# Row maximum as a bias of four short exponentials, in place of a subtraction by VectorE, in the attention over 128 keys; new orders in stages 1 and 2

**Profile.** The page is one execution under the profiler, slowest core; times in us unless marked ns, Lnnn a source line. Parts: engine busy times, 40 slices in busy tenths (PEclk is TensorE's granted clock), DMA queues, the critical chain, the costliest instruction groups (busy, mean ns, idle before and its releaser), DMA issues.

```text
span 1698.9 us, 46753 instructions
## 1 busy us (share of the span) xinstructions
PE 1376.5 (81%) x19192; PEld 1120.8 (66%) x19192; DVE 1166.6 (69%) x3279; ACT 872.7 (51%) x2058; POOL 642.1 (38%) x912
## 2 busy tenths in 40 slices
PE   6899999999859988988989899898997739998000
PEld 5788787888737766766767667676675528887000
DVE  4777887778666888877878787888887631100565
ACT  3556555665425765556566565665666514444000
POOL 6415335243052245433443525535223220000885
PEclk8899999999979999999999999999999959999555
DMA  9932221211110011000010100101000026665232
GB/s 342 381 99 73 66 69 59 87 58 40 61 50 8 9 27 38 25 22 13 24 33 12 40 11 24 36 12 30 21 8 27 14 93 202 202 202 154 62 90 71
DMA packets 114293, 123.04 MB, mean 72 GB/s; under 512 B 21920, under 2 KB 87456, under 8 KB 113824
## 3 DMA queue, kind: packets, MB, share of 16 engines
q1 hardware_dynamic: 107936, 107.46, 19.6%
q0 software_dynamic: 6144, 12.60, 2.6%
HBM read 65.49 MB, written 54.53 MB: 71 GB/s over the span
## 4 chain that ended last, share of the span: by engine, by line
PE 53%; DVE 24%; POOL 8%; ACT 7%; issue 5%; DMA 1%; SPq 1%; DVEq 0%; POOLq 0%; ACTq 0%
PE bank L1847 6%; PE bank L1714 5%; DVE P L1492 4%; PE bank L2101 4%; DVE gs L1491 4%; PE bank L2094 3%; POOL P L1046 3%; PE bank L1726 3%; PE bank L1699 3%; PE bank L1896 2%; PE bank L1970 2%; PE bank L1885 2%; PE bank L1935 2%; PE bank L1892 2%; PE bank L1908 2%
## 5 line engine op out<-in xcount | busy, mean ns | idle before, releaser
L1166 ACT ACTIVATE P<-P 128x512 f32<-128x512 f32 x256 | 160.1, 630 | 99.9 <-DVE P L1492 98.5
L1491 DVE TENSOR_REDUCE gs<-bank 128x8 f32<-128x512 f32 (+1 forms) x256 | 174.5, 682 | 43.2 <-PE bank L1699 21.3
L1714 PE MATMUL bank<-const,P 128*128 128x128 f32 x1152 | 177.2, 284 | 29.4 <-ACT P L1166 20.8
L1492 DVE TENSOR_TENSOR P<-bank,gs 128x512 f32<-128x512 f32 x256 | 177.1, 692 | 8.8
L1714 PEld LDWEIGHTS bank<-const,P 128*128 128x128 f32 x1152 | 130.5, 143 | 70.0 <-ACT P L1166 42.1
L1847 PE MATMUL bank<-XT,wb 128*128 128x256 f32 x512 | 138.2, 397 | 3.1 <-ACT PT L1077 1.2
L1046 POOL DMA_INDIRECT P<-rows_x,places x64 | 64.6, 1009 | 200.9 <-DMA rows_x<-R 183.4
L1172 ACT ACTIVATE PT<-bank 128x512 f32<-128x512 f32 x192 | 109.7, 594 | 51.1 <-PE bank L1714 49.8
L1649 DVE TENSOR_TENSOR R<-bank,Q 128x256 f32<-128x256 f32 x40 | 17.0, 425 | 164.0 <-PE bank L2101 164.0
L989 POOL TENSOR_TENSOR P<-P,gs 128x512 f32<-128x512 f32 x64 | 66.0, 1046 | 155.4 <-DVE gs L1528 154.9
L1263 ACT ACTIVATE PT<-bank,Q 128x256 f32<-128x256 f32 x160 | 67.4, 471 | 84.7 <-PE bank L2094 84.4
(11 more groups left out here) (264 smaller groups left out, 3564.5 us busy)
## 6 DMA issues: line engine op xcount, KB each, us to landing
Q<-in_wm SPq DMA_DIRECT2D x40, 578.0 KB, 3.8
rows_x<-blank SPq DMA_DIRECT2D x4, 4864.0 KB, 33.7
y_mid<-PT SPq DMA_DIRECT2D x16, 512.0 KB, 2.8
y_mid<-D SPq DMA_DIRECT2D x16, 512.0 KB, 2.8
X<-rows_x SPq DMA_DIRECT2D x40, 128.0 KB, 2.2
rows_x<-R SPq DMA_DIRECT2D x40, 128.0 KB, 2.6
wb<-in_wb SPq DMA_DIRECT2D x1, 4228.0 KB, 15.3
V<-in_ctxT SPq DMA_DIRECT2D x32, 128.0 KB, 3.0
```

Source lines behind the costliest of these rows:

```text
L1166: act.activation(P[s][:, i, :], P[s][:, i, :], ACT.Exp, scale=scale).then_inc(p.of(s), 1)
L1491: st2(dve.tensor_reduce(mx, v, AX.X, ALU.max))
L1492: dve.tensor_tensor(P[s][:, i, :].rearrange("p (g m) -> p g m", m=width), v, each(mx, width), ALU.subtract).then_inc(s_sub.of(s), 1)
L1714: last = pe.transpose(tile(banks[s][i], t), tile(P[s][:, i, :], t), ident)
```

**Starting point.**

| what | before |
|---|---|
| median of three runs | 1700.76 us (1695.51 to 1703.92) |
| profiled execution, its own time | 1700.69 us |
| span of its trace | 1698.9 us |
| TensorE matmul busy | 1376.5 us, 81% |
| VectorE busy | 1166.6 us, 69% |
| ScalarE busy | 872.7 us, 51% |
| GpSimd busy | 642.1 us, 38% |
| chain that ended last: TensorE / VectorE / GpSimd / ScalarE | 53% / 24% / 8% / 7% |

**Task.**

```
def _L1_xattn_ref(x, context, w_qkv, w_proj, b_proj):
    scale = D ** (-0.5)                            # D = 8
    ...
    k = jnp.concatenate([extra_k, k], axis=2)      # 64 + 64 keys
    v = jnp.concatenate([extra_v, v], axis=2)
    attn = jnp.einsum('bhnd,bhmd->bhnm', q * scale, k).astype(jnp.float32)
    attn = jax.nn.softmax(attn, axis=-1).astype(dtype)
    out = jnp.einsum('bhnm,bhmd->bhnd', attn, v)
    ...
    return out @ w_proj.T + b_proj
```

**Modification.** The four columns of the constant `quad`, which spread the queries over four groups of heads, now hold minus one over the square root of 8 where they held one. The scores in PSUM are so the negated, scaled ones. In the attention over 128 keys VectorE takes the minimum of each row (the negated maximum) and writes no subtraction; ScalarE reads the bank itself and exponentiates it in four instructions of 128 columns, each with its own per-partition bias. The attention over 64 keys in the sixth layer keeps its subtraction, with a minimum and a scale of -1. The tables of order for SyncE, GpSimd, ScalarE, VectorE and TensorE in stages 1 and 2 are all new; those of the later stages are not touched. The steps of stage 1 themselves are as before.

```diff
 ORDERS = dict(
-    sp1=(0, 2, 1, 2, 0, 1, 2, 2, 3, 2, 0, 2, 1, 1, 0, 1, 2, 1, 1, 2, 3, 1, 2, 2, 1, 1, 3, 1, 2, 1, 3, 1, 4, 2, 3, 1,
+    sp1=(0, 2, 1, 2, 0, 1, 2, 2, 3, 2, 1, 1, 0, 3, 2, 1, 1, 2, 2, 1, 1, 1, 3, 1, 2, 1, 4, 2, 3, 1, 2, 1, 3, 2, 4, 1,
...
+            def exps_of_negated(n, s, stage, use):
+                for i in range(BANKS):
+                    yield part_of(stage, i)
+                    act.wait_ge(b_s_sub.of(s), b_s_sub.at(n, s, i + 1, use=use))
+                    for g in range(4):
+                        ins = act.activation(P[s][:, i, 128 * g:128 * g + 128], banks[s][i][:, 128 * g:128 * g + 128], ACT.Exp,
+                                             bias=gs[s][:, 0, 4 * i + g:4 * i + g + 1], scale=-1.0)
+                    ins.then_inc(b_p.of(s), 1)
...
                 for u in range(TB):
-                    yield from exps(n, s, f"cs{u}", b_s_sub, b_p, 2 + u, 8 ** -0.5)
+                    yield from exps_of_negated(n, s, f"cs{u}", 2 + u)
...
                 for jh in range(2):
-                    yield from exps(n, s, f"fs{jh}", b_s_sub, b_p, 6 + jh, 8 ** -0.5)
+                    yield from exps(n, s, f"fs{jh}", b_s_sub, b_p, 6 + jh, -1.0)
...
-            def subtract_max(n, s, stage, s_ps, s_sub, use, width):
+            def least_of_negated(n, s, stage, use):
+                for i in range(BANKS):
+                    yield part_of(stage, i)
+                    dve.wait_ge(b_s_ps.of(s), b_s_ps.at(n, s, i + 1, use=use))
+                    dve.tensor_reduce(gs[s][:, 0, 4 * i:4 * i + 4], banks[s][i][:, :].rearrange("p (g m) -> p g m", m=128), AX.X,
+                                      ALU.min).then_inc(b_s_sub.of(s), 1)
+
+            def subtract_max(n, s, stage, s_ps, s_sub, use, width, most=ALU.max):
...
-                    st2(dve.tensor_reduce(mx, v, AX.X, ALU.max))
+                    st2(dve.tensor_reduce(mx, v, AX.X, most))
                     dve.tensor_tensor(P[s][:, i, :].rearrange("p (g m) -> p g m", m=width), v,
                                       each(mx, width), ALU.subtract).then_inc(s_sub.of(s), 1)
...
-                        yield from subtract_max(n, s, f"cs{u}", b_s_ps, b_s_sub, 2 + u, 128)
+                        yield from least_of_negated(n, s, f"cs{u}", 2 + u)
...
-                    yield from subtract_max(n, s, f"fs{jh}", b_s_ps, b_s_sub, 6 + jh, SEQ)
+                    yield from subtract_max(n, s, f"fs{jh}", b_s_ps, b_s_sub, 6 + jh, SEQ, ALU.min)
...
-            (p[:, None] // 16) % 2 == np.arange(2), (p[:, None] // 32) % 2 == np.arange(2), (p[:, None] // 8) % 4 == np.arange(4),
+            (p[:, None] // 16) % 2 == np.arange(2), (p[:, None] // 32) % 2 == np.arange(2), -(8 ** -0.5) * ((p[:, None] // 8) % 4 == np.arange(4)),
```

More of the change, by code:

```diff
@@ L122 @@
 ORDERS = dict(
-    sp1=(0, 2, 1, 2, 0, 1, 2, 2, 3, 2, 0, 2, 1, 1, 0, 1, 2, 1, 1, 2, 3, 1, 2, 2, 1, 1, 3, 1, 2, 1, 3, 1, 4, 2, 3, 1,
[3 rows of a table removed]
-    pool1=(0, 3, 1, 1, 0, 1, 1, 1, 2, 2, 3, 1, 0, 1, 3, 1, 0, 1, 1, 1, 2, 1, 1, 1, 2, 1, 3, 1, 1, 1, 3, 1, 1, 1, 2, 1,
[5 rows of a table removed]
-    act1=(0, 4, 1, 3, 0, 1, 2, 3, 3, 1, 0, 1, 3, 2, 1, 1, 0, 2, 2, 1, 0, 4, 1, 1, 3, 1, 0, 1, 2, 1, 0, 1, 1, 2, 3, 1,
[20 rows of a table removed]
-    dve1=(0, 7, 1, 2, 2, 1, 0, 1, 2, 1, 3, 1, 0, 1, 3, 1, 1, 1, 0, 1, 1, 2, 2, 1, 1, 1, 2, 2, 3, 1, 1, 1, 0, 1, 2, 1,
[20 rows of a table removed]
-    pe1=(0, 6, 1, 1, 0, 2, 2, 1, 1, 3, 3, 1, 2, 2, 1, 1, 2, 1, 3, 3, 2, 1, 0, 1, 3, 1, 0, 1, 1, 3, 2, 1, 0, 1, 2, 2,
[25 rows of a table removed]
@@ L201 @@
-    sp2=(0, 1, 1, 1, 0, 1, 2, 1, 1, 1, 3, 1, 0, 2, 1, 2, 2, 2, 3, 1, 2, 1, 4, 1, 3, 2, 5, 1, 4, 1, 5, 1, 4, 2, 6, 1,
-         5, 1, 7, 1, 5, 1, 6, 1, 7, 1, 6, 1, 8, 1, 6, 1, 9, 1, 7, 2, 8, 1, 9, 1, 8, 1, 10, 1, 8, 1, 11, 1, 9, 2, 10,
-         1, 11, 1, 10, 1, 12, 1, 10, 1, 13, 1, 11, 2, 12, 1, 13, 1, 14, 1, 12, 1, 15, 1, 13, 1, 14, 1, 15, 1, 14, 1,
-         15, 1),
-    pool2=(0, 1, 1, 1, 0, 1, 2, 1, 0, 1, 1, 1, 3, 1, 1, 1, 2, 1, 0, 2, 2, 1, 3, 1, 1, 1, 3, 1, 1, 1, 0, 3, 1, 1, 0, 1,
[9 rows of a table removed]
-    act2=(0, 7, 1, 4, 0, 1, 1, 2, 0, 1, 1, 1, 0, 1, 2, 1, 0, 3, 1, 1, 2, 1, 1, 1, 2, 3, 1, 1, 0, 2, 1, 3, 0, 4, 1, 1,
[39 rows of a table removed]
@@ L255 @@
-    dve2=(0, 2, 1, 1, 0, 2, 1, 1, 2, 1, 0, 2, 1, 2, 0, 4, 2, 1, 1, 2, 3, 1, 1, 3, 3, 1, 1, 1, 0, 1, 2, 2, 0, 4, 1, 1,
[31 rows of a table removed]
-    pe2=(0, 10, 1, 1, 0, 1, 1, 4, 0, 4, 1, 6, 0, 1, 2, 1, 0, 1, 1, 4, 0, 4, 2, 4, 0, 2, 2, 2, 1, 1, 0, 4, 1, 1, 0, 1,
[54 rows of a table removed]
+    sp1=(0, 2, 1, 2, 0, 1, 2, 2, 3, 2, 1, 1, 0, 3, 2, 1, 1, 2, 2, 1, 1, 1, 3, 1, 2, 1, 4, 2, 3, 1, 2, 1, 3, 2, 4, 1,
[3 rows of a table added]
+    pool1=(0, 4, 1, 2, 2, 2, 3, 2, 0, 1, 1, 2, 0, 1, 2, 1, 1, 1, 2, 1, 1, 1, 3, 2, 2, 2, 0, 1, 3, 2, 1, 1, 2, 1, 4, 4,
[4 rows of a table added]
+    act1=(0, 4, 1, 3, 2, 1, 0, 1, 2, 2, 3, 3, 1, 1, 0, 3, 1, 1, 2, 1, 0, 1, 3, 1, 0, 1, 1, 1, 0, 2, 1, 1, 2, 1, 0, 1,
[21 rows of a table added]
@@ new lines @@
+    dve1=(0, 7, 1, 1, 0, 1, 1, 1, 2, 1, 3, 1, 2, 1, 0, 1, 3, 1, 1, 3, 0, 1, 2, 1, 1, 1, 3, 1, 1, 1, 2, 2, 3, 1, 1, 1,
[20 rows of a table added]
+    pe1=(0, 8, 1, 1, 2, 2, 1, 1, 2, 1, 1, 1, 3, 1, 1, 1, 2, 1, 3, 2, 1, 1, 3, 1, 2, 1, 0, 1, 3, 1, 1, 1, 0, 1, 1, 2,
[28 rows of a table added]
+    sp2=(0, 1, 1, 1, 0, 1, 2, 1, 1, 1, 3, 1, 0, 2, 1, 2, 2, 1, 3, 1, 2, 2, 4, 1, 3, 2, 5, 1, 4, 1, 6, 1, 5, 1, 7, 1,
+         4, 2, 5, 2, 6, 1, 7, 1, 6, 2, 8, 1, 7, 2, 9, 1, 8, 1, 10, 1, 9, 1, 11, 1, 8, 2, 9, 2, 10, 1, 11, 1, 10, 2,
+         12, 1, 11, 2, 13, 1, 12, 1, 14, 1, 13, 1, 15, 1, 12, 1, 13, 1, 14, 1, 15, 1, 14, 1, 15, 1),
@@ L342 @@
+    pool2=(0, 1, 1, 1, 0, 1, 2, 1, 1, 1, 0, 1, 3, 1, 2, 1, 1, 1, 0, 2, 2, 1, 3, 1, 1, 2, 3, 1, 0, 3, 1, 2, 0, 1, 2, 2,
[10 rows of a table added]
+    act2=(0, 7, 1, 3, 0, 1, 1, 3, 0, 1, 1, 1, 0, 2, 2, 1, 0, 2, 1, 1, 2, 2, 1, 1, 2, 2, 1, 1, 2, 1, 0, 1, 2, 1, 0, 1,
[40 rows of a table added]
+    dve2=(0, 2, 1, 1, 0, 2, 1, 1, 2, 1, 0, 3, 1, 2, 0, 2, 1, 1, 0, 1, 1, 1, 2, 1, 3, 1, 1, 3, 3, 1, 2, 2, 1, 1, 0, 1,
[31 rows of a table added]
+    pe2=(0, 10, 1, 1, 0, 1, 1, 2, 0, 4, 1, 8, 0, 1, 1, 1, 2, 1, 0, 1, 1, 3, 0, 4, 2, 3, 0, 1, 2, 1, 0, 1, 2, 4, 0, 1,
[55 rows of a table added]
     sp3=(0, 2, 1, 2, 2, 2, 3, 2, 0, 1, 4, 2, 1, 1, 5, 2, 2, 1, 6, 2, 3, 1, 7, 2, 4, 1, 8, 2, 5, 1, 9, 2, 6, 1, 10, 2,
```

**Outcome.** The kernel now needs 2.4% less time.

| | before | after |
|---|---|---|
| median | 1702.17 us (1695.51 to 1703.92, 4 runs) | 1660.34 us (1658.57 to 1664.18, 4 runs) |
| span of the trace | 1698.9 us | 1656.8 us |
| stage 2, first combine of VectorE to the experts' first matmul | 481.0 to 1397.5 us | 482.6 to 1355.5 us |
| TensorE / VectorE / ScalarE busy | 81 / 69 / 51% | 82 / 65 / 56% |

The ratio is 0.9764, 95% interval 0.9732 to 0.9797: the kernel is 2.4% faster. All of the 42 us lies in stage 2. These are the two steps that bound it, from the views of the combine's line and of the first expert matmul's line, kernel before and then after (shortest, median and longest duration in ns, start of the first and of the last; in all such lines PE is TensorE, PEld its weight loads, DVE VectorE, ACT ScalarE and POOL GpSimd).

A forecast was written before the change was run, and what follows sets the result against it. Stage 2, about 820 us, was taken as bound by TensorE and VectorE together. About 22 us of TensorE's idle time won, with stage 1's new orders at zero, gave 1678 us, range 1640 to 1712 us.

The forecast's parts named there:

- The load on each engine: Stage 2: VectorE loses 128 subtractions, 88.6 us (about 83% to 72% busy); ScalarE gains 60 to 107 us, ending at 68 to 74%.
- ScalarE's idle time: Stage 2: said to be mostly waits for the subtraction (98.5 us) and to take the added exponential work.
- The path of one bank hardly changes: Stage 2: reduce, subtract, exponential 2.00 us before; reduce and four exponentials 1.78 to 2.15 us after.
- A quarter of TensorE's 90 us of waits: Stage 2: a quarter of TensorE's 90 us idle time is won, about 22 us; TensorE's own work stays.
- The orders: Stage 1: new orders, with no step changed, taken as zero, within 15 us.
- the relief of VectorE: Stage 2: VectorE's projections and normalizations stand behind fewer subtractions, 88.6 us less, so the win is in queueing.
- The other side: Stage 2: longer exponentials delay ScalarE's copies that TensorE awaits; a fifth of 107 us on the path gives 1722 us.

**Why the prediction was right in its sign and short in its size.**

The forecast was 1678 us, 22 us less than before, and 1660.3 us was measured, 42 us less, inside the range of 1640 to 1712 us.

The main cause of the measured gain: the change takes 85 us of work off VectorE in stage 2, and the new orders of stage 2 let the other engines use the time. Both are needed. With the old orders the edited code took 1713.7 us (0.7% slower than before), and with the new orders the unedited code took 1720.8 us (1.2% slower). An idle subtraction put back on VectorE behind each minimum of the changed kernel, whose result nobody reads, made it 1724.1 us, about the time of the unedited code in those orders: the whole gain went, so VectorE's time carries it, not a shorter path.

- **The load on each engine** was said nearly rightly. VectorE was to lose 88.6 us and lost 85 us in stage 2. ScalarE was to gain 60 to 107 us; it gained 55 us in the stage, 63 us over all its exponentials. Four of 128 columns cost 1.11 us per bank, the low end of the 1.10 to 1.47 us forecast, because neighbours overlap (mean 392 ns, busy 276 ns each). One reading was wrong: ScalarE's idle time was called mostly waits for the subtraction (98.5 us), but before the change ScalarE was idle for 391 us of stage 2, and waits ended by TensorE made 263 us of it, waits ended by VectorE 115 us.
- **The path of one bank hardly changes** (2.00 us before, 1.78 to 2.15 us after): right. The minimum takes 0.68 us and the four exponentials 1.11 us, 1.79 us in all. Nor is the path worth much: with VectorE's and ScalarE's load close to that of before, moving the subtraction off it in the new orders brought 7 us (1720.8 to 1713.4 us).
- **A quarter of TensorE's 90 us of waits, about 22 us, comes back and its own work stays**: this is the term that was mis-sized. TensorE's idle time fell by 27 us, from 137.6 to 110.7 us of the whole stage (of the 137.6 us, 97 lie between 550 and 1370 us, the stage as the prediction took it). But its busy time, taken as fixed, fell by 15 us (786.0 to 770.8) with the same matmuls. That 22 lies near 27 is partly luck: the quarter was not derived from any row, and with the edit alone, in the old orders, TensorE's idle time did not fall at all (141 us).
- **The orders**: those of stage 1 were taken as zero, and with them put back the changed kernel took 1660.1 us. But the prediction gave the orders of stage 2 no term and let the relief of VectorE pay by itself. That step failed. With one exponential and one shared bias per bank, so that ScalarE is hardly charged, the relief brought 14 us in the old orders and 77 us in the new ones. Each engine takes its steps in a fixed order, and in the old one VectorE reached its next steps early and waited for TensorE: of 82 us freed 67 became idle. Its waits for the scores of the 128 keys grew most, from 15.6 to 43.2 us. In the new order these waits hardly grew (28.2 to 29.5 us), and of 85 us freed 14 became idle.
- **The other side** named in the prediction, longer exponentials that delay what TensorE waits for, is real and is contained in the result: one exponential per bank in place of four took 1643.3 us, so the split costs 17 us of the gain. In the old orders it costs 27 us (1687.0 to 1713.7 us) and turns the edit into a loss.

Which engine's table decides was not tried. A bunching of the short exponentials in the old orders, tried as the reason, is not borne out: ScalarE is over 90% busy in 4 of 78 stretches of 10 us there, and in 10 in the changed kernel. So it is shown that the old orders leave most of VectorE's free time unused, in waits for TensorE; it is open which steps would have to move, and why the split costs 10 us more in the old orders.

**What to carry to other kernels.**

In a kernel with fixed orders on its engines, work taken off a busy engine paid here only in small part until the orders changed with it; in the old orders most of it turned here into waits at later fixed steps (67 of 82 us), so run the edit and the orders apart before one of them is given the credit. Split one instruction into several only while the engine that takes them has room at the moments that count: four short exponentials per bank paid (1660 us), and eight per bank in the sixth layer on top lost 37 us, in orders that were left as they were. Price a run of short instructions by busy time over count, not by the mean of one.

**What the runs showed of the hardware.**

Neighbouring exponentials on ScalarE overlap. One of 128 columns with a tensor for its bias lasts 392 ns and costs 276 ns of busy time in a run of four; at 64 columns, in runs of eight, it is 375 and 218 ns (111.4 us over 512). The Trainium skill, "ScalarE: Activation LUTs", section "What ACT_TABLE_LOAD costs", gives 280 ns and 0.833 ns a column with such a bias, by estimate 387 ns at 128 columns, and an overlap of about 93 ns back to back. The trace agrees with the 387 ns; at 64 columns its 375 ns are more than the 333 ns that the same estimate gives. The overlap is larger in the trace: 116 ns (392 less 276) averaged over all 512, and the first of a run has no neighbour ahead of it. In the changed kernel four in a row last 1.14 us, so the three overlaps in them are some 143 ns each (four times 392 ns less 1.14 us, by three):

```profile
602.39 1.14 ACT L1178 ACTIVATE P<-bank,gs 128x128 f32<-128x128 f32 x4 [0.15 <-DVE gs L1502]
```

TensorE's granted clock fell after a stretch in which it waited. Two windows of 6 us in the kernel before show one such place (columns: window and its length; busy us of PE, PEld, DVE, ACT and POOL; granted clock, DMA share, GB/s):

```profile
852.00:858.00 6.00, 2.88 (x78) 2.00 (x76) 5.72 (x16) 3.30 (x7) 4.15 (x8) 1.00 0.07 23
858.00:864.00 6.00, 5.38 (x28) 4.67 (x28) 3.29 (x12) 3.10 (x8) 4.14 (x8) 0.72 0.01 4
```

TensorE is busy for 2.88 of 6 us at 2.4 GHz (granted clock 1.00), while VectorE is busy for 5.72; in the next window the mean clock is 0.72, so a part of it ran at 1.2 GHz. Of 78 stretches of 10 us between 560 and 1340 us, 13 were below 1.00 in the kernel before and 2 in the changed one, both at the end of its stage 2. The middle of the stage in windows, kernel before and then changed:

```profile
560.00:900.00 340.00, 305.94 (x5190) 233.89 (x5185) 278.60 (x712) 211.38 (x464) 136.17 (x190) 0.98 0.08 23
900.00:1300.00 400.00, 357.21 (x6338) 280.30 (x6327) 334.00 (x857) 243.92 (x541) 163.88 (x231) 0.98 0.08 22
```

```profile
560.00:900.00 340.00, 311.56 (x5484) 239.64 (x5484) 251.63 (x679) 248.31 (x674) 144.62 (x201) 1.00 0.09 24
900.00:1300.00 400.00, 368.60 (x6482) 282.18 (x6482) 302.53 (x835) 284.10 (x756) 170.85 (x241) 1.00 0.08 23
```

A mean of 0.98 over 740 us is some 30 us at 1.2 GHz and so, as an estimate, up to 15 us lost, the size of the 15 us by which the matmuls got shorter. No run changed the clock alone, and the kernel with one exponential per 128-key bank had 7 stretches below 1.00 with no more matmul time in stage 2 than the changed one (767.6 and 770.8 us), so the clock's share of the 15 us stays open.
